# A layout in device memory: four channels of a partition in one padded row

**Profile.** One profiled execution on the slowest core, in us unless ns is written; L12 is line 12 of the kernel. 1 busy time (PEld: TensorE's weight loads), 2 busy tenths in 40 slices (PEclk: granted clock), 3 DMA queues, 4 the chain that ended last, 5 costly groups with the idle time before them and its releaser, 6 DMA issues.

```text
span 204.2 us, 1212 instructions; the slowest of 8 cores (201.4 to 204.2 us)
## 1 busy us (share of the span) xinstructions
PE 132.8 (65%) x354; PEld 65.8 (32%) x354; DVE 72.0 (35%) x82; ACT 72.9 (36%) x89; POOL 4.9 (2%) x11
## 2 busy tenths in 40 slices
PE   1002539999999999999996023999999995000000
PEld 0000424446445446445442003444544541000000
DVE  5920010425234396234392002025369683000000
ACT  0068399554300999600960645300392000000000
POOL 8100000000000000000000000000000000000000
PEclk9999999999999999999999555599999999555555
DMA  6999999999999999999999999999999999999993
GB/s 170 260 347 260 372 311 295 376 299 369 329 361 324 334 343 376 388 363 337 199 331 318 305 321 308 406 400 358 355 350 345 350 364 353 347 347 344 332 362 154
DMA packets 6184, 67.18 MB, mean 329 GB/s; under 512 B 546, under 2 KB 546, under 8 KB 1570
## 3 DMA queue, kind: packets, MB, share of 16 engines
q1 hardware_dynamic: 6176, 67.11, 97.4%
q10 hardware_dynamic: 2, 0.00, 0.0%
HBM read 33.55 MB, written 33.55 MB: 329 GB/s over the span
## 4 chain that ended last, share of the span: by engine, by line
PE 40%; DMA 36%; ACT 4%; DVE 2%; issue 2%; SPq 0%; ACTq 0%; DVEq 0%
PE att L358 35%; DMA img<-x 21%; DMA out<-img 14%; ACT sum_junk L206 3%; PE z_left L332 2%; PE z_left L327 2%; DVE img L280 1%; PE z_left L340 1%; PE z_right L348 1%; ACT prob L218 0%; SPq L145 0%; DVE left_rep L261 0%; DVE prob L273 0%; ACT tanh_q L213 0%; DVE half_q L266 0%
## 5 line engine op out<-in xcount | busy, mean ns | idle before, releaser
L358 PE MATMUL att<-img,prob 128*128 128x512 f32 x256 | 117.4, 616 | 1.0 <-DVE prob L273 1.0
L358 PEld LDWEIGHTS att<-img,prob 128*128 128x128 f32 x256 | 49.7, 198 | 60.0 <-issue 60.0
L206 ACT ACTIVATE sum_junk<-img 128x2048 bf16<-128x2048 f32 x32 | 61.1, 1910 | 19.0 <-DMA img<-x 16.9
L280 DVE SCALAR_TENSOR_TENSOR img<-att,img 128x1024 f32<-128x1024 f32 x32 | 38.9, 1222 | 58.5 <-PE att L358 58.5
L327 PE MATMUL z_left<-band_q,left_rep 128*128 128x256 f32 x16 | 6.8, 539 | 32.3 <-DVE left_rep L261 32.3
L295 DVE TENSOR_SCALAR img<-img,gain 128x4096 f32<-128x4096 f32 x8 | 18.5, 2350 | 0.4
L224 ACT ACTIVATE gain<-z_right,half_bias 128x2 f32<-128x2 f32 x4 | 1.1, 263 | 46.0 <-PE z_right L348 46.0
L327 PEld LDWEIGHTS z_left<-band_q,left_rep 128*128 128x128 f32 x16 | 3.5, 250 | 35.6 <-issue 35.5
L261 DVE TENSOR_SCALAR left_rep<-ones,left_sum 128x128 f32<-128x128 f32 x8 | 2.6, 342 | 26.5 <-ACT sum_junk L206 26.5
L332 PEld LDWEIGHTS z_left<-left_rep,band_q 128*128 128x128 f32 x32 | 6.0, 263 | 0.5
L206 ACT ACTIVATION_READ_ACCUMULATOR sum_junk<-img 128x1 f32 x32 | 6.0, 187 | 0.0
(11 more groups left out here) (18 smaller groups left out, 13.2 us busy)
## 6 DMA issues: line engine op xcount, KB each, us to landing
img<-x SPq DMA_DIRECT2D x16, 2048.0 KB, 31.4
out<-img SPq DMA_DIRECT2D x14, 2048.0 KB, 29.7
out<-img SPq DMA_DIRECT2D x4, 1024.0 KB, 31.9
taps_row<-conv ACTq DMA_DIRECT2D x1, 0.0 KB
```

The source lines that it names most:

```text
L206: nc.scalar.activation(sum_junk[:, :], img[:, n % SLOTS, FIRST_TILE[side] + t, s * SUM:(s + 1) * SUM], ACT.Copy, accum_out=into[:, t, s:s ...
L280: nc.vector.scalar_tensor_tensor(xl, att[:, (n * G + g) % GBUF], 1.0, xl, ALU.add, ALU.mult)\
L358: att_mm = nc.tensor.matmul(att[:, group % GBUF, d, :], prob[:, n % 2, c, d * P:(d + 1) * P], img[:, n % SLOTS, c, g * GC:(g + 1) * GC], s ...
```

**Starting point.**

| measure | value |
|---|---|
| median of 3 runs | 207.43 us (207.39 to 208.02) |
| the profiled execution, its own time | 205.84 us |
| its span on the slowest core | 204.2 us |
| spans of the 8 cores | 201.4 to 204.2 us |
| TensorE busy (matmul) | 132.8 us, 65% of the span |
| VectorE busy | 72.0 us, 35% |
| ScalarE busy | 72.9 us, 36% |
| read and written in device memory, one core | 33.55 MB and 33.55 MB |
| loads: count, size, median from issue to landing | 16 of 2048 KB, 31.4 us |
| stores: count, size, median | 14 of 2048 KB, 29.7 us; 4 of 1024 KB, 31.9 us |

**Reference program.**

```python
N, C, H, W = x.shape                       # 32, 512, 64, 64, float32
xl, xr = jnp.split(x, 2, axis=1)           # 256 channels each
Ch = C // 2
g = jnp.mean(xl, axis=(2, 3)).reshape(N, 1, Ch)
q = jax.nn.sigmoid(_conv1d(g, w_q, b_q))[:, 0, :]        # 5 taps over the channels
qk = q[:, :, None] * q[:, None, :]
qk = jax.nn.softmax(qk.reshape(N, Ch * Ch), axis=-1).reshape(N, Ch, Ch)
value = xl.transpose(0, 2, 3, 1).reshape(N, H * W, Ch)
att = jnp.einsum('npc,ncd->ndp', value, qk).reshape(N, Ch, H, W)
x1 = xl * att
gl = jnp.mean(xr, axis=(2, 3)).reshape(N, 1, Ch)
al = jax.nn.sigmoid(_conv1d(gl, w_loc, b_loc)).reshape(N, Ch, 1, 1)
x2 = xr * al + xr
return jnp.concatenate([x1, x2], axis=1) + x
```

**Patch.** In device memory, the input and the output of a core change from four images of [512 channels, 64 x 64] to four images of [128 rows, 16,896 values]. Row p holds channels p, p + 128, p + 256 and p + 384 one after another (65,536 bytes) and then 512 unused values (2,048 bytes). The host arranges the rows before the launch and takes them apart after it. The transfers keep their number, order, sizes and places in on-chip memory; only the addresses in device memory differ.

```diff
--- before.py
+++ after.py
@@ -13,18 +13,21 @@
 from contextlib import ExitStack
 
 NCORES = 8
-
-
-def gated_channel_kernel(nc: bass.Bass, x: bass.AP, conv: bass.AP, out: bass.AP):
+PARTITIONS = 128
+ROW_PAD = 512
+
+
+def gated_channel_kernel(nc: bass.Bass, x: bass.AP, conv: bass.AP, out: bass.AP, channels: int):
 
     fp32 = mybir.dt.float32
     bf16 = mybir.dt.bfloat16
     ALU = mybir.AluOpType
     ACT = mybir.ActivationFunctionType
 
-    N, C, H, W = x.shape
-    P = 128
-    HW = H * W
+    N, P, ROW = x.shape
+    TILES = channels // P
+    C = channels
+    HW = (ROW - ROW_PAD) // TILES
     CH = C // 2
     T = CH // P
     K = conv.shape[1] - 1
@@ -61,9 +64,10 @@
 
         return [(0, HW)]
 
-    x_t = x.rearrange("n (t p) h w -> n t p (h w)", p=P)
-    out_t = out.rearrange("n (t p) h w -> n t p (h w)", p=P)
-    out_p = out.rearrange("n (t p) h w -> n p t (h w)", p=P)
+
+    x_t = x[:, :, 0:TILES * HW].rearrange("n p (t c) -> n t p c", t=TILES)
+    out_t = out[:, :, 0:TILES * HW].rearrange("n p (t c) -> n t p c", t=TILES)
+    out_p = out[:, :, 0:TILES * HW].rearrange("n p (t c) -> n p t c", t=TILES)
     FIRST_TILE = {"left": 0, "right": T}
 
     ctx = ExitStack()
@@ -390,10 +394,11 @@
     def dram(name, shape, kind):
         return nc.dram_tensor(name, shape, fp32, kind=kind).ap()
 
-    x = dram("x", [images, channels, height, width], "ExternalInput")
+    row = channels // PARTITIONS * height * width + ROW_PAD
+    x = dram("x", [images, PARTITIONS, row], "ExternalInput")
     conv = dram("conv", [2, taps + 1], "ExternalInput")
-    out = dram("out", [images, channels, height, width], "ExternalOutput")
-    gated_channel_kernel(nc, x, conv, out)
+    out = dram("out", [images, PARTITIONS, row], "ExternalOutput")
+    gated_channel_kernel(nc, x, conv, out, channels)
     return nc
 
 
@@ -403,7 +408,12 @@
                      np.concatenate([np.asarray(L0_conv_w_loc).reshape(-1), np.asarray(L0_conv_b_loc)])])
     images = x.shape[0] // NCORES
     nc = build_program(images, x.shape[1], x.shape[2], x.shape[3], conv.shape[1] - 1)
-    in_maps = [{"x": np.ascontiguousarray(x[core * images:(core + 1) * images]), "conv": conv}
-               for core in range(NCORES)]
+    tiles = x.shape[1] // PARTITIONS
+    row = tiles * x.shape[2] * x.shape[3]
+    rows = np.zeros((x.shape[0], PARTITIONS, row + ROW_PAD), x.dtype)
+    rows[:, :, :row] = x.reshape(x.shape[0], tiles, PARTITIONS, -1).swapaxes(1, 2).reshape(-1, PARTITIONS, row)
+    in_maps = [{"x": rows[core * images:(core + 1) * images], "conv": conv} for core in range(NCORES)]
     result = run_bass_kernel_spmd(nc, in_maps, core_ids=list(range(NCORES)))
-    return np.concatenate([result.results[core]["out"] for core in range(NCORES)], axis=0)
+    out = np.concatenate([result.results[core]["out"] for core in range(NCORES)], axis=0)
+    out = out[:, :, :row].reshape(x.shape[0], PARTITIONS, tiles, -1).swapaxes(1, 2)
+    return np.ascontiguousarray(out).reshape(x.shape)
```

**Estimate beforehand.** The prediction took the kernel as bound by its transfers (67.18 MB at 329 GB/s, 204.2 us). With no work removed or added, placement gains 0.9 us: 207.4 - 0.9 = 206.5 us, range 202.5 to 211.0.

**Effect.** The kernel now needs 0.54% less time.

The changed kernel takes 206.28 us (median of 22 executions, 205.55 to 207.61), the kernel before 207.38 us beside it (22 executions, 206.69 to 208.31). The ratio is 0.9946, with a 95% interval of 0.9932 to 0.9960: faster by half a per cent, 1.1 us.

The account below looks back on a forecast made before the run.

Parts of the forecast that it names:

- the transfers bind: Whole span: queue packets fill 97.4% of the DMA engines' span, 67.18 MB at 329 GB/s being 204.2 us; TensorE's changes are absorbed.
- the change adds and removes no work: Whole kernel: same bytes, order and instructions, packets staying at about 6,184; work removed 0, added 0.
- a tenth of a possible 9 us: Whole span: better placement in memory was expected to gain a tenth of some 9 us, 207.4 - 0.9 = 206.5 us.
- the ceiling: From 40 to 160 us: 341 GB/s raised to the best stretch's 359 bounds the gain at 6 us, some 9 overall.
- The sum: Transfer time over the span: 207.4 us less 0.9 us from placement, with no work removed or added, gives 206.5 us.
- The reason given: Device memory addresses: neighbouring partitions 66 KB apart instead of exactly 16 KB, so engines in step start rotated by 2 KB.
- The rival to the other side: Spread rows, reads beside writes lose locality: mean drops 1.8% to 323 GB/s, 207.4 + 3.7 = 211.1 us; chance of slower 0.32.

**Why the prediction came out as it did.**

The prediction was 206.5 us, range 202.5 to 211.0; measured are 206.28 us and a ratio of 0.9946. The kernel is faster by 1.1 us.

The main cause: memory serves the same packets a little faster at the new addresses, for all eight cores together. When the changed kernel was run again beside the kernel before on one chip (11 and 22 executions), it lowered the cores' mean span by 0.94 us (203.36 to 202.42) and the slowest core's by 1.05 us, where the kernel before, run twice side by side, had means 0.26 us apart. In this order of the rows the padding is needed for it: the same rows without padding had a mean span 0.5 and 1.0 us longer than before, and no gain. In which stretch the rate is won is not shown: from 0 to 80 us, mostly loads, two profiles of the same changed kernel have 324.0 and 328.4 GB/s a core, and three with the old input layout 321.1 to 323.8. The rest is evenness between the two cores of a pair: with any input layout other than the old one their spans lay 0.9 to 1.2 us apart instead of 1.6 to 2.0. Since the slowest core sets the time, this was worth 0.1 us of the 1.05 above, 0.3 us with the new layout for the input alone, and up to 0.7 us with rows padded by 64 KB on another chip. (A pair is two neighbouring cores, 0 and 1, 2 and 3 and so on; the mean span is over the 8 cores and all executions.)

- That the transfers bind, so that the time moves only by their rate, held. All layouts have the same packets (6,184) and instructions, the queue fills 97 to 98% of the span in each, and the times spread from 0.9945 to 1.0022 of before by addresses alone. (That 67.18 MB at 329 GB/s make up the span shows nothing, as the 329 is the bytes over the span.) What does show it: in the profile of the kernel before, two of the eight cores had TensorE at a granted clock of 0.816 and busy for 153 us instead of 131 to 134, and their spans, 203.6 and 202.7 us, lie in the middle of the 201.4 to 204.2 us.
- That the change adds and removes no work held: packets, bytes and engine times agree (TensorE 131.7 us after, 132.8 before).
- The size, a tenth of a possible 9 us, was 0.9 us and measured 1.1. No row gave the tenth, so its closeness is luck. (6 us in 120 scale to 10 us over the span, not 9.) And the ceiling was wrong. The sum measured what placement could give by the step from the mean of 40 to 160 us up to the best stretch's 359 GB/s. But the stretches differ by their mix of loads and stores, whatever the layout: over all eleven profiles the eight cores averaged 311 to 328 GB/s from 0 to 80 us, 317 to 326 from 80 to 125 us and 353 to 357 from 125 to 190 us. No layout lifted the middle to the level of the late stretch, or the late stretch itself. The kernel before, 125 to 190 us, cores 0 and 1:

```profile
core 0: us, PE busy (x) PEld busy (x) DVE busy (x) ACT busy (x) POOL busy (x), PEclk, DMA share, GB/s
125.00:190.00 65.00, 42.57 (x108) 19.51 (x107) 23.45 (x22) 10.12 (x15) 0.00 (x0) 0.82 1.00 357
...
core 1: us, PE busy (x) PEld busy (x) DVE busy (x) ACT busy (x) POOL busy (x), PEclk, DMA share, GB/s
125.00:190.00 65.00, 45.33 (x118) 22.19 (x118) 24.92 (x24) 10.35 (x17) 0.00 (x0) 0.82 1.00 357
```

357 + 357 = 714 GB/s for the pair. The whole change did not raise this stretch (355.6 and 355.8 GB/s a core in its two profiles, 357.0 before) and ran the stretch before it, 80 to 125 us, slower (319.0 and 319.3 for 324.6 before). The Trainium skill, "HBM Reference", section "Specifications (TRN2)", states about 716 GB/s for the domain that a pair of cores shares, about 358 for each: the trace agrees over this stretch of 65 us, with 714 and 357, but not in every short one: from 82 to 87 us the cores 0 and 1 of the kernel before moved 387 and 380 GB/s, 767 together.
- The reason given, starts rotated by 2 KB where they had lain exactly 16 KB apart, fell. With 64 KB of padding nothing is rotated below 128 KB and the ratio is 0.9945; without padding it is 0.9991 and 1.0022, and with 256 bytes 0.9969. With the channels in their old order and each 16 KB followed by 2 KB, which rotates by the same 2 KB, the ratio was 0.9976, all of it by evenness, and the mean span was not shorter (204.28 us for 203.91). That padding is needed in this row order is shown, that rotation is how it works is not. The Trainium skill, "DMA: Bandwidth & Descriptors", section "Latency and other measured facts", tells of row distances of 512 KB and more at powers of two that slow the transfers, and that 4 KB of padding on a distance of 4 MB restored them, with aliasing as its unverified inference. The runs agree that a small padding can restore a rate (64 KB rows, 0.8% between 1.0022 and 0.9945), but 128 KB, a power of two, lost nothing here; no run had 512 KB.
- The rival to the other side, lost locality once reads run beside writes, is seen as a rate and not in the sum: from 80 to 125 us, where the loads of the last image run among stores, the profiles with a new input layout average 317.2 to 321.5 GB/s a core, those with the old one 322.6 to 326.3, 1.6% more on average. The prediction set it against the gain as an alternative; the two happened together.
- What the prediction had no term for is the pair. It reckoned with one core's rate, while the time is that of the slowest of eight. How unequal the two cores of a pair are stood in the profile before: their spans are 201.4 and 204.2, 201.9 and 204.1 us in the first two pairs. In the first 80 us the two are 7 to 12 GB/s apart with the old input layout, also where only the output changed, and 2 to 6 with every new one, even the rows without padding that gain nothing.

What stays open: what in the memory makes rows of 64 KB end to end slow, whether it is the distance of the rows or the other places at which padded images and the output begin, how much of the rate is won in which stretch (in the profiles of the first measurement the first 80 us show no difference, 323.8 and 324.0 GB/s), and whether the output's layout adds to the input's. The mean span fell by 0.21 us with the input alone, by 0.24 us with the output alone and by 0.94 us with both. By ratio the input alone had 0.9972 (0.9949 to 0.9994), both together 0.9953 (0.9936 to 0.9971) and the output alone 0.9993, with intervals that touch.

**What to carry to other kernels.**

Where transfers fill the span, compare the spans of all cores over many executions, their mean for the rate and the slowest's distance from it for evenness: one profile of each kernel hid a gain of 0.5%. Change one direction at a time: the new input layout alone was 0.9972, the new output alone 0.9993. Where rows are joined into long ones, try a gap between them: 64 KB rows end to end were 0.5 to 0.8% slower than the same rows with 256 bytes or 64 KB between them.

**What the hardware showed that was not expected.**

- Two cores of a pair running the same program on equal amounts of data do not share evenly. With 16 KB rows end to end their spans lay 1.6 to 2.0 us apart on average, and which of the two was faster changed from one execution to the next; with five other distances of the rows of the input the distance was 0.9 to 1.2 us.
- A gap of 256 bytes after each 64 KB row lowered the mean span by 0.97 us (206.70 to 205.73), side by side on one chip.
- A layout can be even and yet slower in all: rows of 64 KB without padding had 0.99 and 1.15 us within a pair, and a mean span 0.47 and 0.99 us longer than before.
- TensorE's granted clock didn't matter: in one execution of the kernel before, two cores at 0.816 and busy for 153 us ended at 203.6 and 202.7 us, beside six at 0.88, busy for 131 to 134 us, that ended at 201.4 to 204.2 us.
